# One-hots of the dense tiles: the sources spread over PSUM by TensorE and copied by ScalarE, in place of a broadcast load

## The chip, the cores and the metric

The kernel runs on one core of one Trainium2 chip. The metric is the device time of one launch in microseconds (us); smaller is better. A core has TensorE (PE; its weight loads are PEld), VectorE (DVE), ScalarE (ACT), GpSimd (POOL) and SyncE (SP, which here only issues DMAs), a 128-partition SBUF, and PSUM in 8 banks of 512 float32 per partition.

## The reference, cut to what matters

A graph of 6250 nodes with 32 features and 206250 edges goes through four parts in a row, each followed by a residual and a layernorm: three weighted hops, three spline convolutions with batch norm, a graph Laplacian, and a plain neighbour sum.

```
for _ in range(3): X = segment_sum(w * X[col], row)              # L0: three hops
z   = einsum('nc,kco->nko', x, W)                                # L1, three times
msg = sum_s basis[:, s] * z[src, wi[:, s]]; agg = segment_sum(msg, dst) / cnt
x   = bn(leaky(agg + x @ R + b) + x)
lap = segment_sum(w * (u[col] - u[row]), row)                    # L2
out = segment_sum(x[edge_neighbors[1]], edge_neighbors[0])       # L3
```

The change touches none of this arithmetic. It lies in a preparation stage: before the first part the kernel sorts the edges and writes one-hot matrices to DRAM, with which TensorE later gathers node rows as matrix products.

## The kernel before, in words

`build` runs its stages one after the other, with a barrier of all engines behind each. In order: setup, sorting, `one_hots` (the one-hots by block), `dense_hots` (the stage of this change), and then the hops, the convolutions (which load the table that `dense_hots` writes), the Laplacian and the sum.

`dense_hots` makes, for 882 tiles of 128 edges ("dense tiles"), a matrix that says for each edge which of the 128 lanes and of DB = 7 blocks its source is. WINDOWS = 126 windows of SECTIONS = 7 tiles are worked off in UNITS = 63 units of two windows, that is 14 tiles or 1792 edges a unit. A unit's result is 128 partitions x 2 windows x 7 blocks x 896 edges in fp8. Two slots alternate, for the input `lanes` and for the result `hots`.

- SyncE loads the records of the dense tiles (L1132, 7 DMAs). TensorE turns the last field of each record, the source, so that the edges of a tile lie along a row (L1168, 7 float32 matmuls), ScalarE copies that to SBUF as float16 (L1175), and SyncE stores the rows in the DRAM table `dense_source_rows` (L1134).
- For each unit SyncE loads the unit's 1792 sources from that table into all 128 partitions (L1139, a broadcast). The load of unit u+2 is issued right behind the store of unit u, because it reuses the slot of `lanes`.
- VectorE compares these 1792 values with the lane number of its partition, once for each of the first six blocks (L1214, six instructions a unit). ScalarE makes the seventh block in two steps, a distance (L1186, Abs) and one minus it cut at zero (L1190, Relu), each over 1792 columns.
- SyncE stores the finished unit (L1147, one DMA) when both engines are done with it (`made`, `made_last`). Semaphores `stored0` and `stored1` say that a slot of `hots` may be written again; `lanes0` and `lanes1` that a broadcast has landed.

GpSimd has nothing to do here, and TensorE nothing after its seven matmuls. The order on each engine is the order of the code; nothing else schedules it.

Of the kernel before, what the change touches and what calls it, by code (L numbers as in the profile page):

```python
# [6 lines left out]
F16 = mybir.dt.float16  # L7
# [73 lines left out]
class Memory:  # L81

    def __init__(self, nc, ctx):
# [81 lines left out]
        self.dense_rows = dram("dense_source_rows", [DTILES, P], F16)  # L165
# [942 lines left out]
def dense_hots(nc, mem):  # L1108

    n = SECTIONS * P  # L1110
    room = Room(mem.arena[:, :])
# [6 lines left out]
    far = room(2 * n, BF16).rearrange("p (w n) -> p w n", w=2)  # L1118
# [4 lines left out]
    with semaphores(nc, "dense", "loaded turned copied rows_stored lane_made made far_made made_last lanes0 lanes1 "  # L1123
                                 "stored0 stored1 sp_passed dve_passed act_passed") as s:
        with nc.Block() as block:
# [3 lines left out]
            def _(sp):  # L1129
                dense = mem.dense[0:DROWS, :].rearrange("(p a t) f -> p a (t f)", p=P, a=SECTIONS)  # L1130
                for a in range(SECTIONS):
                    sp.dma_start(source[:, a].rearrange("p t f -> p (t f)"), dense[:, a, :]).then_inc(s["loaded"], 16)  # L1132
                sp.wait_ge(s["copied"], SECTIONS)
                sp.dma_start(mem.dense_rows.rearrange("(a t) e -> t a e", a=SECTIONS),  # L1134
                             rows[0:WINDOWS, :, :]).then_inc(s["rows_stored"], 16)
                sp.wait_ge(s["rows_stored"], 16)

                def load(slot, u):
                    sp.dma_start(lanes[:, slot].rearrange("p w n -> p (w n)"),  # L1139
                                 mem.dense_rows.rearrange("(u t) e -> u (t e)", t=2 * SECTIONS)[bass.ds(u, 1), :]  # L1140
                                 .to_broadcast([P, 2 * n])).then_inc(s[f"lanes{slot}"], 16)
# [8 lines left out]

                load(0, 0)
                load(1, 1)
# [4 lines left out]
                store(0, UNITS - 3)  # L1157
                load(0, UNITS - 1)
                store(1, UNITS - 2)
# [4 lines left out]
            @block.tensor  # L1164
            def _(pe):
                for a in range(SECTIONS):
                    pe.wait_ge(s["loaded"], 16 * SECTIONS)
                    nc.tensor.matmul(mem.ps[0:WINDOWS, a, 0:P], source[:, a, :, FIELDS - 1], mem.ident[:, :],  # L1168
                                     start=True, stop=True).then_inc(s["turned"], 1)

            @block.scalar
            def _(act):
                for a in range(SECTIONS):
                    act.wait_ge(s["turned"], a + 1)
                    nc.scalar.activation(rows[0:WINDOWS, a, :], mem.ps[0:WINDOWS, a, 0:P],  # L1175
                                         ACT.Copy).then_inc(s["copied"], 1)
# [18 lines left out]
                with act.Fori(1, UNITS // 2) as i:  # L1195
                    last(0, 2 * i, i)
                    last(1, 2 * i + 1, i)
                last(0, UNITS - 1, UNITS // 2)

            @block.vector  # L1200
            def _(dve):
# [1379 lines left out]
```

## Time and profile before

| | us |
|---|---|
| median of 3 runs | 10441.78 |
| lowest and highest of them | 10435.03, 10444.29 |
| the profiled execution, its own time | 10440.99 |
| span of the profiled execution | 10439.3 |
| of it, `dense_hots` from its first DMA (3020.7) to its barrier (3509) | 488 |

All figures below are from one profiled execution. "Busy" is the time that an engine was executing; a row with an arrow in brackets names how long the engine sat idle before the instruction, and what released it. Engines overlap, so the busy shares do not sum to the span. Over the whole span PE is busy for 67%, DVE 63%, POOL 59% and ACT 29%; the mean granted TensorE clock is 0.805 of full speed (2.4 GHz).

### The profile page before, as it was taken

The page shows a single profiled execution, that of the slowest core. Times are in us where ns is not written, and L with a number is a line of the kernel's source. Part 1 is how long each engine was busy: PE and PEld are TensorE (multiplying, and loading weights), DVE is VectorE, ACT ScalarE, POOL GpSimd, SP SyncE. Part 2 cuts the span into 40 slices and gives each one's busy share as a digit, 9 for nine tenths or more (in the row PEclk, how much of TensorE's full clock was granted, in tenths as well). Part 3 has the DMA queues.
Part 4 walks back from the last instruction along what each step waited for, and adds up shares of the span by engine and source line. Part 5 has one row for each costly group of instructions (what it writes and reads, how often), then busy time and mean ns, then how long its engine had stood idle before and what let it go on. Part 6 is the DMA issues. An engine that isn't in the chain of part 4 may idle for free. (4 is left out here: it accounts for less than half of the span.)

```text
span 10439.3 us, 282697 instructions
## 1 busy us (share of the span) xinstructions
PE 7016.3 (67%) x100436; PEld 6092.2 (58%) x100436; DVE 6574.0 (63%) x13114; ACT 3067.2 (29%) x6344; POOL 6125.3 (59%) x6504
## 2 busy tenths in 40 slices
PE   3554444435400489878888848888885888885877
PEld 1222222224400489868878848777775888874877
DVE  6665555558729767656666645666654666664666
ACT  1111111136615456532222212222221222221544
POOL 3777777766630255546666645666663666664544
PEclk8665665556555799979999978999996999997988
DMA  4000000024338767643333312333321333330665
GB/s 85 10 11 11 10 11 11 11 80 149 138 128 290 254 229 254 232 142 101 98 101 97 101 31 86 93 94 94 94 74 40 100 98 101 97 101 20 238 209 198
DMA packets 587680, 1127.85 MB, mean 108 GB/s; under 512 B 230280, under 2 KB 436409, under 8 KB 585402
## 3 DMA queue, kind: packets, MB, share of 16 engines
q1 hardware_dynamic: 404110, 1055.24, 30.0%
q0 software_dynamic: 174080, 63.69, 4.1%
q10 hardware_dynamic: 9216, 5.77, 0.3%
q8 instruction: 110, 1.80, 0.1%
q14 instruction: 164, 1.34, 0.0%
HBM read 891.44 MB, written 232.77 MB: 108 GB/s over the span
## 5 line engine op out<-in xcount | busy, mean ns | idle before, releaser
L1778 POOL DMA_INDIRECT arena<-node_table,index_slots x3312 | 3130.1, 945 | 1881.0 <-issue 1007.1
L605 POOL DMA_INDIRECT records_by_block<-arena x1616 | 1549.0, 959 | 634.4 <-issue 502.4
L1260 POOL TENSOR_TENSOR arena<-arena 128x416 f32<-128x416 f32 x980 | 926.5, 945 | 1421.8 <-ACT arena L1356 1421.2
L1319 PE MATMUL ps<-x_parts,arena 128*128 128x32 bf16 x36015 | 1054.1, 176 | 666.0 <-DVE x_parts L1406 634.6
L1319 PEld LDWEIGHTS ps<-x_parts,arena 128*128 128x128 fp8e4 x36015 | 989.7, 96 | 694.3 <-issue 689.6
L1837 PE MATMUL ps<-x_parts,nodes 128*128 128x96 bf16 x18522 | 974.3, 219 | 592.8 <-issue 348.3
L1837 PEld LDWEIGHTS ps<-x_parts,nodes 128*128 128x128 fp8e4 x18522 | 938.7, 106 | 639.5 <-issue 632.4
L1845 PE MATMUL ps<-arena 128*128 128x256 f32 x5292 | 1262.9, 391 | 0.0
L2065 DVE TENSOR_TENSOR arena<-arena,ps 32x12 f32 x1656 | 256.2, 155 | 1363.5 <-DVE arena L2065 1139.4
L1856 PE MATMUL ps<-arena 128*128 128x160 f32 x6624 | 1025.9, 309 | 123.1 <-DVE arena L2049 121.4
L1845 PEld LDWEIGHTS ps<-arena 128*128 128x128 f32 x5292 | 1002.7, 196 | 125.4
L1856 PEld LDWEIGHTS ps<-arena 128*128 128x128 f32 x6624 | 959.9, 196 | 167.8 <-DVE arena L2049 129.5
L1949 ACT ACTIVATE arena<-ps 128x384 f32<-128x384 f32 x828 | 613.5, 841 | 1087.4 <-PE ps L1856 1084.3
L1957 ACT ACTIVATE arena<-ps 128x256 f32<-128x256 f32 x378 | 234.7, 621 | 2343.9 <-PE ps L1845 1608.6
L623 PE MATMUL ps<-arena,ones_bf 1*128 1x392 bf16 (+1 forms) x404 | 174.1, 531 | 1044.7 <-DVE arena L735 998.3
L2027 DVE TENSOR_TENSOR arena<-arena,ps 128x1792 f32<-128x1792 f32 x378 | 763.9, 2021 | 13.0
L1332 PE MATMUL ps<-arena 128*128 128x96 bf16 x12250 | 682.8, 206 | 32.0 <-DVE arena L1424 11.9
L1356 ACT ACTIVATE arena<-arena 128x416 bf16<-128x416 f32 x980 | 526.0, 537 | 600.8 <-DVE arena L1415 486.4
L1415 DVE TENSOR_TENSOR arena<-ps,slot_weight 128x416 f32<-128x416 f32 (+1 forms) x784 | 450.5, 575 | 363.4 <-PE ps L1319 362.9
L623 PEld LDWEIGHTS ps<-arena,ones_bf 1*128 1x128 bf16 x404 | 26.6, 99 | 1060.5 <-DVE arena L722 1060.5
L1424 DVE TENSOR_TENSOR arena<-arena 128x416 bf16<-128x416 f32 x980 | 624.3, 637 | 5.5 <-ACT arena L1363 5.4
L2015 DVE TENSOR_TENSOR arena<-arena,ps 128x1280 f32<-128x1280 f32 x414 | 615.6, 1487 | 14.3
(289 smaller groups left out, 11525.7 us busy)
## 6 DMA issues: line engine op xcount, KB each, us to landing
nodes<-dense_onehots SPq DMA_DIRECT2D x378, 784.0 KB
arena<-onehot_of_dst SPq DMA_DIRECT2D x245, 800.0 KB, 6.2
arena<-onehot_of_src SPq DMA_DIRECT2D x245, 800.0 KB, 4.3
dense_onehots<-nodes SPq DMA_DIRECT2D x63, 1568.0 KB, 6.2
arena<-node_table,index_slots POOLq DMA_INDIRECT x3312
onehot_of_dst<-arena SPq DMA_DIRECT2D x49, 800.0 KB
onehot_of_src<-arena SPq DMA_DIRECT2D x49, 800.0 KB
arena<-basis_factors SPq DMA_DIRECT2D x414, 88.0 KB
```

The lines of the kernel that those rows point to most:

```text
L605: nc.gpsimd.indirect_dma_start(mem.records, bass.IndirectOffsetOnAxis(q.place[:, slot, j:j + 1], 0), q.slot[:, slot, j, :], None).then_inc ...
L1260: nc.gpsimd.tensor_tensor(rest[:, ring, 0:n, :], msg[:, ring, 0:n, :], parts[:, ring, 0:n, 0:C], ALU.subtract).then_inc(s["rest_made"], 1)
L1319: last = nc.tensor.matmul(mem.ps[:, ring, n * C:(n + 1) * C], to_edge[:, slot, t, :], value, start=(part == 0), stop=(part == 2))
L1332: last = nc.tensor.matmul(mem.ps[:, 4 + slot, 0:3 * C], to_node[:, slot, t, :], parts[:, ring, n, :], start=(t == 0), stop=(t == TC - 1))
L1424: v.tensor_tensor(parts[:, ring, 0:n, 2 * C:3 * C], rest[:, ring, 0:n, :], parts[:, ring, 0:n, C:2 * C], ALU.subtract).then_inc(s["parts_m ...
L1778: nc.gpsimd.indirect_dma_start(stage[:, slot, j, :], None, table, bass.IndirectOffsetOnAxis(mem.index[:, slot, j:j + 1], 0)).then_inc(s[f" ...
L1837: last = nc.tensor.matmul(drawn_rows(t, t + 1), hots[:, slot, d, t, :], mem.parts[:, b, :], start=(d == 0), stop=(d == DB - 1))
L1845: last = nc.tensor.matmul(mem.ps[:, 2, 0:DW * KS * KS], left_d[:, slot, t, :, :].rearrange("p k c -> p (k c)"), right_d[:, slot, t, :, :]. ...
L1856: last = nc.tensor.matmul(mem.ps[:, bank, col:col + W * KS * KS], left[:, slot, j, :, :].rearrange("p k c -> p (k c)"), right[:, slot, j, ...
L1949: kept = nc.scalar.activation(out, mem.ps[:, h, 0:half * KS * KS].rearrange("p (n k) -> p n k", k=KS * KS), ACT.Copy)
L2015: v.tensor_tensor(right[:, slot, :, :, :], window[:, slot, :, :].unsqueeze(3).to_broadcast([P, J, W, KS * KS]), factors(slot)[:, :, 0:KS * ...
L2027: v.tensor_tensor(right_d[:, slot, :, :, :], window_d[:, slot, :, :].unsqueeze(3).to_broadcast([P, SECTIONS, DW, KS * KS]), at[:, :, 0:KS ...
```

## The change

The table `dense_source_rows` and all that serves it go: the seven turning matmuls, their copies, the store and the 63 broadcast loads. In their place:

- VectorE once makes a float16 identity and a float16 copy of all 882 sources, edges along the partitions (`all_lanes`, 128 x 882). For each unit it copies the unit's 14 columns into one of two small slots, `unit_lanes` (`prepare`, 128 x 14); it does so for unit u+2 as the first thing in unit u.
- TensorE makes 14 matmuls of 128x128 a unit. The weights are one column of `unit_lanes` repeated 128 times, the moving operand is the identity, so that each partition of PSUM gets the tile's 128 sources in a row. The slots are PSUM banks 0 to 3 and 4 to 7. It waits for `unit_ready` and for `far_made` of the unit two before.
- ScalarE copies the 1792 columns from PSUM to `lanes` in SBUF as float16 (`lanes_ready`, for VectorE), then takes the distance for its own block from PSUM too, then the Relu as before. The copy waits for `made` of the unit two before (VectorE has left the slot of `lanes`), the Relu for the slot of `hots` to be stored.
- VectorE's six comparisons are the same instructions on the same float16 operands in SBUF. SyncE only stores.

```diff
-        self.dense_rows = dram("dense_source_rows", [DTILES, P], F16)
...
-    rows = room(SECTIONS * P, F16).rearrange("p (a e) -> p a e", e=P)
-    lanes = room(2 * 2 * n, F16).rearrange("p (a w n) -> p a w n", a=2, w=2)
+    all_lanes = room(DTILES, F16)
+    unit_lanes = room(2 * T, F16).rearrange("p (a t) -> p a t", a=2)
+    lanes = room(2 * 2 * n, F16).rearrange("p (a n) -> p a n", a=2)
+    ident = room(P, F16)
...
+    def spread_lanes(slot):
+        return mem.ps[:, 4 * slot:4 * slot + 4, :].rearrange("p a n -> p (a n)")
...
-                sp.wait_ge(s["copied"], SECTIONS)
-                sp.dma_start(mem.dense_rows.rearrange("(a t) e -> t a e", a=SECTIONS),
-                             rows[0:WINDOWS, :, :]).then_inc(s["rows_stored"], 16)
-                sp.wait_ge(s["rows_stored"], 16)
-
-                def load(slot, u):
-                    sp.dma_start(lanes[:, slot].rearrange("p w n -> p (w n)"),
-                                 mem.dense_rows.rearrange("(u t) e -> u (t e)", t=2 * SECTIONS)[bass.ds(u, 1), :]
-                                 .to_broadcast([P, 2 * n])).then_inc(s[f"lanes{slot}"], 16)
...
-                with sp.Fori(0, UNITS // 2 - 1) as i:
+                with sp.Fori(0, UNITS // 2) as i:
                     for slot in range(2):
                         store(slot, 2 * i + slot)
-                        load(slot, 2 * i + slot + 2)
...
             @block.tensor
             def _(pe):
-                for a in range(SECTIONS):
-                    pe.wait_ge(s["loaded"], 16 * SECTIONS)
-                    nc.tensor.matmul(mem.ps[0:WINDOWS, a, 0:P], source[:, a, :, FIELDS - 1], mem.ident[:, :],
-                                     start=True, stop=True).then_inc(s["turned"], 1)
+                def spread(slot, u):
+                    pe.wait_ge(s["unit_ready"], u + 1)
+                    if not isinstance(u, int) or u > 1:
+                        pe.wait_ge(s["far_made"], u - 1)
+                    pe.sem_inc(s["pe_passed"], 1)
+                    for t in range(T):
+                        last = nc.tensor.matmul(spread_lanes(slot)[:, t * P:(t + 1) * P],
+                                                unit_lanes[:, slot, t:t + 1].to_broadcast([P, P]), ident,
+                                                start=True, stop=True)
+                    last.then_inc(s["spread"], 1)
...
-                def last(slot, u, k):
-                    act.wait_ge(s[f"lanes{slot}"], 16 * k + 16)
-                    if not isinstance(k, int) or k:
-                        act.wait_ge(s[f"stored{slot}"], 16 * k)
+                def last_block(slot, u, k):
+                    act.wait_ge(s["spread"], u + 1)
+                    if not isinstance(u, int) or u > 1:
+                        act.wait_ge(s["made"], u - 1)
                     if not isinstance(u, int) or u:
                         act.wait_ge(s["made_last"], u)
                     act.sem_inc(s["act_passed"], 1)
-                    nc.scalar.activation(far, lanes[:, slot], ACT.Abs, bias=lane[:, DB - 1:DB],
+                    nc.scalar.activation(lanes[:, slot, :], spread_lanes(slot)[:, 0:2 * n],
+                                         ACT.Copy).then_inc(s["lanes_ready"], 1)
+                    nc.scalar.activation(far, spread_lanes(slot)[:, 0:2 * n], ACT.Abs, bias=lane[:, DB - 1:DB],
                                          scale=-1.0).then_inc(s["far_made"], 1)
+                    if k:
+                        act.wait_ge(s[f"stored{slot}"], 16 * k[0])
                     act.wait_ge(s["far_made"], u + 1)
...
+                v.tensor_copy(ident, mem.ident[:, :]).then_inc(s["lane_made"], 1)
+                dve.wait_ge(s["loaded"], 16 * SECTIONS)
+                v.tensor_copy(all_lanes.rearrange("p (a t) -> p a t", a=SECTIONS),
+                              source[:, :, :, FIELDS - 1]).then_inc(s["lane_made"], 1)
+                dve.wait_ge(s["lane_made"], 2)
+
+                def prepare(slot, u):
+                    v.tensor_copy(unit_lanes[:, slot, :], all_lanes[:, bass.ds(u * T, T)]).then_inc(s["unit_ready"], 1)
 
                 def make(slot, u, k):
-                    dve.wait_ge(s[f"lanes{slot}"], 16 * k + 16)
-                    if not isinstance(k, int) or k:
-                        dve.wait_ge(s[f"stored{slot}"], 16 * k)
+                    dve.wait_ge(s["lanes_ready"], u + 1)
                     dve.sem_inc(s["dve_passed"], 1)
+                    if not isinstance(u, int) or u < UNITS - 2:
+                        prepare(slot, u + 2)
+                    if k:
+                        dve.wait_ge(s[f"stored{slot}"], 16 * k[0])
+                        dve.sem_inc(s["dve_passed"], 1)
                     for d in range(DB - 1):
```

How the instructions stand on VectorE in the body of the loop over pairs of units, before the change (`ISA` and `REGISTER_ALU` are steps of the engine's sequencer; the two rows of `x5` are the rest of a unit's six comparisons):

```order
L1220 ISA
L1214 TENSOR_SCALAR nodes<-arena,nodes 128x2x896 [waits dense_lanes0,dense_stored0]
L1214 TENSOR_SCALAR nodes<-arena,nodes 128x2x896 x5
L1214 TENSOR_SCALAR nodes<-arena,nodes 128x2x896 [waits dense_lanes1,dense_stored1]
L1214 TENSOR_SCALAR nodes<-arena,nodes 128x2x896 x5
L1220 REGISTER_ALU
L1220 COMPARE_AND_BRANCH
```

And the same loop of VectorE in the changed kernel (the comparisons are L1231 there, the small copy of `prepare` is L1220):

```order
L1220 ISA [waits dense_lanes_ready]
L1220 COPY arena<-arena 128x14
L1228 REGISTER_ALU
L1231 TENSOR_SCALAR nodes<-arena,nodes 128x2x896 [waits dense_stored0]
L1231 TENSOR_SCALAR nodes<-arena,nodes 128x2x896 x5
L1220 ISA [waits dense_lanes_ready]
L1220 COPY arena<-arena 128x14
L1231 TENSOR_SCALAR nodes<-arena,nodes 128x2x896 [waits dense_stored1]
L1231 TENSOR_SCALAR nodes<-arena,nodes 128x2x896 x5
L1240 REGISTER_ALU
L1240 COMPARE_AND_BRANCH
```

The six comparisons stay six. In front of each unit's first one stands a small copy now, and the wait for a landed broadcast has become one for ScalarE's copy.

On ScalarE, one unit of the same loop before the change (the second of the pair):

```order
L1186 ACTIVATE nodes<-arena,nodes 128x1792 [waits dense_made_last,dense_lanes1,dense_stored1]
L1188 REGISTER_ALU
L1190 ACTIVATE nodes<-nodes,ones 128x2x896 [waits dense_far_made]
```

And the same unit on ScalarE in the changed kernel:

```order
L1189 ACTIVATE arena<-ps 128x1792 [waits dense_made_last,dense_spread,dense_made]
L1191 ACTIVATE nodes<-ps,nodes 128x1792
L1197 ACTIVATE nodes<-nodes,ones 128x2x896 [waits dense_stored1,dense_far_made]
```

One more instruction of 1792 columns stands in front, two of the three read PSUM, and the wait for the stored slot has moved from the first instruction to the last.

## Rows read from the trace of the kernel before

**Rows 1.** Stretches: engines' busy time, granted PE clock, DMA share, GB/s.

```profile
core 0: us, PE busy (x) PEld busy (x) DVE busy (x) ACT busy (x) POOL busy (x), PEclk, DMA share, GB/s
3021.00:3047.00 26.00, 0.25 (x1) 0.25 (x2) 0.23 (x3) 0.00 (x0) 0.00 (x0) 0.50 0.93 383
3057.00:3504.00 447.00, 0.00 (x0) 0.00 (x0) 405.15 (x378) 225.26 (x126) 0.00 (x0) 0.50 0.80 286
3504.00:3528.00 24.00, 0.00 (x0) 0.00 (x0) 6.53 (x4) 0.00 (x0) 0.00 (x0) 0.50 0.80 227
3528.00:3532.00 4.00, 3.22 (x121) 3.25 (x122) 1.81 (x3) 1.26 (x4) 0.66 (x1) 0.50 0.16 67
```

**Rows 2.** Groups by line: count, busy us, mean ns, idle before, releasers.

```profile
L1214 DVE TENSOR_SCALAR nodes<-arena,nodes 128x1792 fp8e4<-128x1792 f16 x378 | 405.1, 1147 | 76.8 <-DMA arena<-dense_source_rows 76.7
L1186 ACT ACTIVATE nodes<-arena,nodes 128x1792 bf16<-128x1792 f16 x63 | 112.6, 1788 | 216.9 <-DMA arena<-dense_source_rows 216.7
L1190 ACT ACTIVATE nodes<-nodes,ones 128x1792 fp8e4<-128x1792 bf16 x63 | 112.6, 1788 | 7.5
```

**Rows 3.** Timeline, one pair of units: start, us, engine, line, what released it.

```profile
3099.86 12.84 DVE L1214 TENSOR_SCALAR nodes<-arena,nodes 128x1792 fp8e4<-128x1792 f16 x12 [1.32 <-DMA arena<-dense_source_rows]
...
3106.57 0.41 SPq L1147 DMA_DIRECT2D dense_onehots<-nodes  x1
3107.16 0.34 SPq L1139 DMA_DIRECT2D arena<-dense_source_rows  x1
...
3114.02 1.15 DVE L1214 TENSOR_SCALAR nodes<-arena,nodes 128x1792 fp8e4<-128x1792 f16 x1 [1.33 <-DMA arena<-dense_source_rows]
```

**Rows 4.** DMA issues in 3057 to 3490: count, KB each, median us to landing.

```profile
dense_onehots<-nodes SPq DMA_DIRECT2D x61, 1568.0 KB, 6.2
arena<-dense_source_rows SPq DMA_DIRECT2D x61, 448.0 KB, 6.7
```

**Rows 5.** The same view of the last store alone, 3500 to 3508.

```profile
dense_onehots<-nodes SPq DMA_DIRECT2D x1, 1568.0 KB, 5.3
```

**Rows 6.** Timeline from the landed records to the first comparison.

```profile
3046.75 3.69 PE L1168 MATMUL ps<-identity,arena 128*126 128x128 f32 x14 [203.28 <-DMA arena<-dense_records]
...
3050.78 0.36 SPq L1134 DMA_DIRECT2D dense_source_rows<-arena  x1
3053.41 0.81 SPq L1139 DMA_DIRECT2D arena<-dense_source_rows  x2
...
3057.20 1.15 DVE L1214 TENSOR_SCALAR nodes<-arena,nodes 128x1792 fp8e4<-128x1792 f16 x1 [35.97 <-DMA arena<-dense_source_rows]
```

**Rows 7.** Timeline, the last unit.

```profile
3496.70 6.46 DVE L1214 TENSOR_SCALAR nodes<-arena,nodes 128x1792 fp8e4<-128x1792 f16 x6 [1.05 <-DMA arena<-dense_source_rows]
```

**Rows 8.** Timeline of `one_hots`: small VectorE copies, and TensorE's spreading matmuls.

```profile
2612.64 2.93 PE L949 MATMUL ps<-identity_bf,nodes 128*128 128x128 bf16 x26
...
2616.20 0.20 DVE L1053 COPY nodes<-nodes 128x150 bf16 x1
...
2616.30 0.24 DVE L1054 CAST nodes<-arena 128x100 bf16 x1
2616.46 6.82 DVE L1071 TENSOR_TENSOR arena<-nodes,ps 128x6400 fp8e4<-128x6400 bf16 x1
```

**Rows 9.** Groups by line and shape, ScalarE reading PSUM; one strided VectorE copy.

```profile
L1949 ACT ACTIVATE arena<-ps 128x384 f32<-128x384 f32 x828 | 613.5, 841 | 1087.4 <-PE ps L1856 1084.3 <-issue 3.1
L1957 ACT ACTIVATE arena<-ps 128x256 f32<-128x256 f32 x378 | 234.7, 621 | 2343.9 <-PE ps L1845 1608.6 <-PE ps L1875 735.3
L1012 ACT ACTIVATE arena<-ps,lane 128x1024 bf16<-128x1024 f32 x196 | 212.4, 1109 | 209.0 <-PE ps L949 205.0 <-ACT arena L1019 3.8
L1978 ACT ACTIVATE nodes<-ps 98x160 f32<-98x160 f32 x36 | 10.9, 303 | 45.3 <-PE ps L1825 45.3
L1175 ACT ACTIVATE arena<-ps 126x128 f16<-126x128 f32 x7 | 1.9, 277 | 211.5 <-PE ps L1168 211.5
L1089 DVE COPY slot_weight<-arena 128x2450 f32<-128x2450 f32 x1 | 2.3, 2346 | 37.2 <-DMA arena<-records_by_block 37.2
```

More of the change, by code:

```diff
@@ L1110, in dense_hots @@
     n = SECTIONS * P
+    T = 2 * SECTIONS
     room = Room(mem.arena[:, :])
     record = room(DTILES * FIELDS)
[L1113 to L1114 removed]
+    all_lanes = room(DTILES, F16)
+    unit_lanes = room(2 * T, F16).rearrange("p (a t) -> p a t", a=2)
+    lanes = room(2 * 2 * n, F16).rearrange("p (a n) -> p a n", a=2)
+    ident = room(P, F16)
     room = Room(mem.scratch)
@@ L1117, in dense_hots @@
     hots = hots_flat.rearrange("p (a w d n) -> p a w d n", a=2, w=2, d=DB)
-    far = room(2 * n, BF16).rearrange("p (w n) -> p w n", w=2)
+    far = room(2 * n, BF16)
     lane = room(DB)
@@ L1121, in dense_hots @@
     UNITS = WINDOWS // 2
-    with semaphores(nc, "dense", "loaded turned copied rows_stored lane_made made far_made made_last lanes0 lanes1 "
-                                 "stored0 stored1 sp_passed dve_passed act_passed") as s:
+    def spread_lanes(slot):
+        return mem.ps[:, 4 * slot:4 * slot + 4, :].rearrange("p a n -> p (a n)")
+    with semaphores(nc, "dense", "loaded lane_made unit_ready spread lanes_ready far_made made made_last "
+                                 "stored0 stored1 sp_passed dve_passed act_passed pe_passed") as s:
         with nc.Block() as block:
@@ L1165, in _ @@
             def _(pe):
-                for a in range(SECTIONS):
-                    pe.wait_ge(s["loaded"], 16 * SECTIONS)
-                    nc.tensor.matmul(mem.ps[0:WINDOWS, a, 0:P], source[:, a, :, FIELDS - 1], mem.ident[:, :],
-                                     start=True, stop=True).then_inc(s["turned"], 1)
+                def spread(slot, u):
[8 more added lines that the diff above has]
+                    last.then_inc(s["spread"], 1)
+                spread(0, 0)
+                spread(1, 1)
+                with pe.Fori(1, UNITS // 2) as i:
+                    spread(0, 2 * i)
+                    spread(1, 2 * i + 1)
+                spread(0, UNITS - 1)
             @block.scalar
             def _(act):
[L1173 to L1176, printed above, removed]
                 act.wait_ge(s["lane_made"], 1)
-                def last(slot, u, k):
-                    act.wait_ge(s[f"lanes{slot}"], 16 * k + 16)
-                    if not isinstance(k, int) or k:
-                        act.wait_ge(s[f"stored{slot}"], 16 * k)
+                def last_block(slot, u, k):
+                    act.wait_ge(s["spread"], u + 1)
+                    if not isinstance(u, int) or u > 1:
+                        act.wait_ge(s["made"], u - 1)
                     if not isinstance(u, int) or u:
@@ L1213, in make @@
                     for d in range(DB - 1):
-                        ins = v.tensor_scalar(hots[:, slot, :, d, :], lanes[:, slot], lane[:, d:d + 1], None,
-                                              ALU.is_equal, saturate=False)
+                        ins = v.tensor_scalar(hots[:, slot, :, d, :],
+                                              lanes[:, slot, :].rearrange("p (w n) -> p w n", w=2), lane[:, d:d + 1],
+                                              None, ALU.is_equal, saturate=False)
@@ L1216, in make @@
                     ins.then_inc(s["made"], 1)
-                make(0, 0, 0)
-                make(1, 1, 0)
-                with dve.Fori(1, UNITS // 2) as i:
-                    make(0, 2 * i, i)
-                    make(1, 2 * i + 1, i)
-                make(0, UNITS - 1, UNITS // 2)
+                prepare(0, 0)
+                prepare(1, 1)
+                make(0, 0, None)
+                make(1, 1, None)
+                with dve.Fori(1, UNITS // 2 - 1) as i:
+                    make(0, 2 * i, [i])
+                    make(1, 2 * i + 1, [i])
@@ L1226 @@
+                make(0, UNITS - 3, [UNITS // 2 - 1])
+                make(1, UNITS - 2, [UNITS // 2 - 1])
+                make(0, UNITS - 1, [UNITS // 2])
 HOP = ("x_loaded split_steps x_ready loaded_edge0 loaded_edge1 loaded_node0 loaded_node1 gathered multiplied "
```

22 lines of the change are left out of this document (8 added, 14 removed).

## The prediction

> **What bounds the kernel now.** The page of the whole run is no guide here: the change stays inside one stage of some 488 us, so I read that stage alone. First the table of stretches [rows 1]. Between 3057 and 3504 VectorE is busy for 405 of 447 us, ScalarE for 225, TensorE and GpSimd for nothing, the DMA engines for 0.80. VectorE is near its limit but not at it. Then the groups by line [rows 2]: all of VectorE's idle time, 76.8 us, is released by one thing, the landing of a broadcast from `dense_source_rows`. 36.0 us of that lie before the first comparison [rows 6], the other 40.8 inside the loop. ScalarE waits for the same loads, which costs nothing, as it has time to spare.
>
> The timeline of one pair of units shows how the wait comes about [rows 3]. A run of twelve comparisons takes 12.84 us without a gap, the thirteenth comes 1.32 us later, so a pair takes 14.16 us. The first unit of the pair ends at 3106.32 (half of the run: 12.84 - 0.08 of overlap, over 12, is 1.063 us a comparison and 6.38 a unit). SyncE issues its store at 3106.57 and behind it, at 3107.16, the load for the unit that reuses the slot; this load lands after 6.7 us [rows 4], at about 3113.9, and the comparison starts at 3114.02. So the chain that sets the loop is: unit done, 0.25 us to the store's issue, 0.6 to the load's issue, 6.7 to landing: 7.7 us, while the other unit covers only 6.4. The load moves 448 KB and takes longer than the 1568 KB store in front of it, since it queues behind it.
>
> **The change, part by part.** The sum is made against the profiled execution, 10440.99 us (span 10439.3 and 1.7 around it); the median of the runs shown, 10441.78, is 0.8 above it.
>
> *The loop on VectorE.* From the first comparison at 3057.20 [rows 6] to the end of the last, 3496.70 + 6.46 = 3503.16 [rows 7], it takes 445.96 us. The 378 comparisons at 1.063 are 401.9 us, and they stay, with the same operands. What is added is the small copy of 128x14 in front of 61 of the 63 units. The nearest rows are the two small copies at the same kind of place in `one_hots` [rows 8]: L1053 (128x150) is followed after 0.10 us, L1054 (128x100, an address from a register as here) after 0.16. From below the copy could cost nothing, if the step hid in the overlap of its neighbours; from above all of L1054's 0.24 and two steps of the sequencer that do not hide, some 0.09 each by the same 0.10 pitch, 0.42 in all. I take 0.13, the middle of the two starts: 61 x 0.13 = 7.9 us. The loop becomes 401.9 + 7.9 = 409.8, a unit 6.51, and 36.2 us are saved.
>
> The Trainium skill, VectorE: DVE Perf Modes, section on the TRN2 errata, speaks against small instructions: each one out of SBUF pays a fixed time whatever its width, there with a measured fixed term of about 150 cycles at 0.96 GHz. By that the copy costs an estimated 0.17 us and the 61 of them 10 us instead of 8; the starts in rows 8 lie at and below it.
>
> *What is late next.* Three things could hold VectorE in the load's place. (a) The store of the slot: issued 0.25 us after the unit's end, it lands after 6.2 us with a load behind it [rows 4] and after 5.3 with nothing behind it [rows 5]. The change leaves each store alone in the queue, so 5.3 is the nearer row: 5.6 us after the unit's end, against 6.38 + 0.13 of the other unit. Even 6.2 gives 6.45, just hidden. The price if the cover is gone is half of what it is late, per unit. (b) ScalarE. Copy from PSUM: 277 ns for 128 columns (L1175) and 26 ns more for 32 more (L1978), 0.81 ns a column [rows 9], so 277 + 1664 x 0.81 = 1.62 us. The distance, from PSUM too: 1109 at 1024 columns (L1012), + 768 x 0.81 = 1.73 in place of 1.79. Relu 1.79 [rows 2]. With 0.3 for three starts 5.4 us a unit, against 6.51. The far bound is the strided copies L1949 and L1957: (841 - 621) / 128 = 1.72 ns a column, which gives 3.14 + 2.43 + 1.79 + 0.3 = 7.7. I take the near rows, as L1175 and L1012 are the same instruction over contiguous columns. (c) The order on ScalarE. Its Relu of unit u now waits for the stored slot, 5.6 us after the end of unit u-2 (call that 0), and ends at 7.5; behind it stands the copy for u+1, done at 9.2; VectorE wants it at 13.0. Slack 3.8 us, 2.9 if the store takes 6.2.
>
> *TensorE.* 26 such matmuls take 2.93 us at low clock [rows 8], 14 of them some 1.7, in a gap of a whole unit; hidden. Without cover the price would be the same 1.7 once, at the start. The granted clock is 0.50 in this stage and until 3532 [rows 1], which is the lower of its two levels, 1.2 GHz; behind this stage TensorE idles for 24 us anyway, so I expect nothing from its new activity. At most the 4 us at half clock would shrink by 2.
>
> *The start.* Before: records landed at 3046.75, then turning, copies, a store, a broadcast, first comparison at 3057.20: 10.45 us [rows 6]. After: the strided float16 copy of 882 columns, by L1089's 2346 ns for 2450 some 0.9 [rows 9]; two small copies 0.3; 14 matmuls 1.7; ScalarE's copy 1.6; four hand-overs and a last small copy, 0.6. Together 5.1, so 5.3 saved. Bounds: 3.5 (no hand-overs, fast clock) to 10.45 (no gain). The records' load itself is unchanged, and so is the end, where the last store already has nothing behind it [rows 5].
>
> *Sum:* 36.2 + 5.3 = 41.5 us. 10440.99 - 41.5 = 10399.5, against the median some 10400.
>
> **Rivals.**
> *The small copy is not cheap.* VectorE's sequencer now meets two waits and two register steps a unit where it had one wait. If nothing of it hides, a unit is 6.38 + 0.42 = 6.80 and the loop 401.9 + 25.6: saved 18.5 + 5.3, time 10418. For it: each step is serial code on one engine. Against: L1054 with the same kind of address starts its successor after 0.16 [rows 8].
> *The wait moves to the store.* If the landing of the store takes 7.4 us after its issue, a pair is 6.46 + 0.25 + 7.4 = 14.1 as before, and only the start is gained: 10436. For it: the DMA engines are busy for 0.80 of the stage. Against: 6.2 with more traffic, 5.3 with less [rows 4, 5].
> *ScalarE becomes the bound.* The mechanism is the price of a PSUM column. If the wide reads went at the 1.72 ns of L1949 and L1957, a unit would take 7.7 us on ScalarE, and VectorE would wait for `lanes_ready` each time: 63 x 7.7 = 485, 39 more than now, less the 5.3 of the start: about 10475, slower. It decides from 6.51 us a unit on and makes the kernel slower from 7.08 (445.96 / 63, a bit more with the start's gain). For it: the two busiest PSUM readers of the kernel are that slow. Against: they write with a stride, and L1012 at 1024 columns isn't slow [rows 9].
> *The stage gains and the rest loses.* A DRAM table of 882 x 128 x 2 bytes goes, and the tables behind it move. Nothing in the trace prices that. The three runs before spread over 9 us; if twice that were lost elsewhere the time would be 10420.
>
> **How the numbers follow.** Forecast, VectorE's own work sets the loop, 0.72, by itself 10391 to 10411 (copy between 0 and 0.25 us, start within 2, runs within 5); dear small copy 0.11; wait for the store 0.06; loss elsewhere 0.06; ScalarE 0.05. The range 10388 to 10423 takes in the forecast, most of the dear copy and half of the loss elsewhere. About 0.2%, or 21 us, is what a measurement of this kernel tells from no change, so the border is 10421. Faster: 0.72 and most of the dear copy and half of the loss elsewhere, 0.84. Same: the store and what is left, 0.11. Slower: 0.05.
>
> **What would show it.** Right: VectorE's comparisons run on through the stage with 6.5 us from unit to unit, no idle time released by ScalarE or a DMA; ScalarE's copy takes 1.6 us and its distance 1.7; the stores land after some 5.3; the first comparison starts 5 us after the records land; stages behind this one take what they took. Wrong: VectorE idle in front of its first comparison of each unit, with ScalarE's copy or the store named as its releaser, more than 0.2 us around the small copy, or comparisons that take longer than 1147 ns while ScalarE reads PSUM and writes SBUF.

## The result, and the profile after

| | before | after |
|---|---|---|
| median | 10438.41 (4 runs) | 10302.33 (4 runs) |
| lowest and highest | 10433.19, 10444.29 | 10297.90, 10306.36 |
| profiled execution, its span | 10440.99, 10439.3 | 10301.28, 10299.6 |
| mean granted TensorE clock | 0.805 | 0.812 |
| packets of queue q14 (VectorE's instructions) | 164 | 69 |

The kernel is 136 us faster, a ratio of 0.9869 [0.9852, 0.9886]. The forecast was 10400, the range ended at 10388: the sign is right, the size is not, by a factor of three. The spans differ by 139.7 us, and the first question is where. Both traces are cut at the same instructions: the first load of the hops (`in_x`) for the end of `dense_hots`, and the starts of the first and last matmul of each convolution's gather.

| stretch | before | after | difference |
|---|---|---|---|
| up to the first load of the hops | 3514.11 | 3468.10 | -46.0 (of it 1.2 already ahead of the stage) |
| first convolution | 1376.8 | 1379.7 | +2.9 |
| second convolution | 1471.2 | 1372.9 | -98.3 |
| third convolution | 1375.0 | 1379.9 | +4.9 |
| the rest | | | -3.2 |

**The stage itself** did what was planned. The groups by line of the changed kernel, 3019 to 3470 (count, busy us, mean ns, idle before and its releasers):

```profile
L1231 DVE TENSOR_SCALAR nodes<-arena,nodes 128x1792 fp8e4<-128x1792 f16 x378 | 406.1, 1217 | 0.0
L1197 ACT ACTIVATE nodes<-nodes,ones 128x1792 fp8e4<-128x1792 bf16 x63 | 112.7, 1788 | 72.1 <-DMA dense_onehots<-nodes 71.8
L1191 ACT ACTIVATE nodes<-ps,nodes 128x1792 bf16<-128x1792 f32 x63 | 110.1, 1747 | 0.0
L1189 ACT ACTIVATE arena<-ps 128x1792 f16<-128x1792 f32 x63 | 104.8, 1663 | 221.9 <-PE ps L1166 212.4 <-ACT nodes L1197 6.2
L1220 DVE COPY arena<-arena 128x14 f16 (+1 forms) x63 | 14.6, 234 | 3.7 <-ACT arena L1189 3.6
```

Of the 76.8 us that VectorE idled in this stage [rows 2], the 40.8 inside the loop are gone. Ahead of the first unit it still waits 25.05 us for the records (the row of L1215 below) and 3.7 us for ScalarE's first copy, in place of 36.0. ScalarE waits 71.8 us for stores, the wait that moved to its Relu, and behind the first unit VectorE waits neither for ScalarE nor for a DMA. One unit in the loop, by the timeline (start, us, engine, line, idle before):

```profile
3069.63 0.17 DVE L1220 COPY arena<-arena 128x14 f16 x1
3069.70 6.47 DVE L1231 TENSOR_SCALAR nodes<-arena,nodes 128x1792 fp8e4<-128x1792 f16 x6
...
3070.86 1.66 ACT L1189 ACTIVATE arena<-ps 128x1792 f16<-128x1792 f32 x1
...
3075.37 1.79 ACT L1197 ACTIVATE nodes<-nodes,ones 128x1792 fp8e4<-128x1792 bf16 x1 [1.21 <-DMA dense_onehots<-nodes]
3076.07 0.18 DVE L1220 COPY arena<-arena 128x14 f16 x1
```

These rows show a unit of 3076.07 - 3069.63 = 6.44 us, and comparisons that start 0.07 us behind the small copy. The start of the stage, from the landed records on:

```profile
3045.18 1.17 DVE L1215 CAST arena<-arena 128x882 f16<-128x882 f32 x1 [25.05 <-DMA arena<-dense_records]
...
3046.71 3.15 PE L1166 MATMUL ps<-arena 128*128 128x128 f16 x28 [204.54 <-DVE arena L1220]
3048.47 1.66 ACT L1189 ACTIVATE arena<-ps 128x1792 f16<-128x1792 f32 x1 [212.42 <-PE ps L1166]
...
3050.36 6.46 DVE L1231 TENSOR_SCALAR nodes<-arena,nodes 128x1792 fp8e4<-128x1792 f16 x6
```

That is 5.2 us to the first comparison, against 10.45 [rows 6]. From there the loop takes 406.1 us, to 3456.5.

**The second convolution** runs the same code on the same data in both kernels. Its stretch in the view by windows (length, then busy time and count of PE, PEld, DVE, ACT, POOL, then PE clock, DMA share, GB/s), before first:

```profile
6307.00:7778.00 1471.00, 1239.49 (x12479) 1150.09 (x12480) 946.92 (x1629) 325.71 (x744) 935.13 (x992) 0.93 0.32 94
```

The row of the instruction queue q14 in the DMA view of the same stretch (packets, MB, share):

```profile
q14 instruction: 99, 0.81, 0.2%
```

And the changed kernel, by windows, and then its q14:

```profile
6263.00:7636.00 1373.00, 1193.75 (x12485) 1106.03 (x12486) 947.15 (x1629) 326.10 (x744) 934.79 (x991) 0.97 0.34 100
```

```profile
q14 instruction: 5, 0.04, 0.0%
```

VectorE, ScalarE and GpSimd are busy for the same time with the same counts, so no instruction of theirs became cheaper; the engines idled less. What differs is that before, 99 packets of instructions were fetched for VectorE, and after, 5. The waits of VectorE in the two stretches (what waits <- what for: us, times, longest), before:

```profile
DVE arena L2065 <- issue: 117.4, 59, 3.9
DVE arena L2024 <- issue: 57.3, 19, 3.2
```

After, where the same two lines are L2087 and L2046:

```profile
DVE arena L2087 <- issue: 39.8, 22, 2.8
DVE arena L2046 <- issue: 8.1, 19, 0.5
```

"issue" is idle time in which the engine waited for nothing that the profile shows. After the change these two lines lost 127 us less of it; 98 of that reached the end of the stretch. Both lines stand in one loop, to whose start VectorE returns 19 times in each convolution (the count of L2024). The 99 packets are 95 more than the 4 of a convolution that isn't slow: five for each return. By their times in the trace, four of the five start within 10 us, and the fifth stands alone, in the middle between two such groups.

### The profile page after: what moved, and what is told of

Its sections match the earlier page's. It is cut to its first block and busy times, and to the rows that moved or that the text cites. A ratio compares the mean times of both kernels' runs of the same rounds, so it can differ in the third digit from the quotient of the medians.

```text
span 10299.6 us, 284734 instructions
## 1 busy us (share of the span) xinstructions
PE 7073.0 (69%) x101304; PEld 6135.5 (60%) x101304; DVE 6575.6 (64%) x13179; ACT 3161.7 (31%) x6400; POOL 6126.4 (59%) x6504
## 5 line engine op out<-in xcount | busy, mean ns | idle before, releaser
L1859 PE MATMUL ps<-x_parts,nodes 128*128 128x96 bf16 x18522 | 943.4, 216 | 541.6 <-issue 346.9
L1859 PEld LDWEIGHTS ps<-x_parts,nodes 128*128 128x128 fp8e4 x18522 | 908.3, 104 | 588.4 <-issue 581.3
L2087 DVE TENSOR_TENSOR arena<-arena,ps 32x12 f32 x1656 | 255.9, 155 | 1322.0 <-DVE arena L2087 1169.1
```

The source lines that it names most:

```text
L1859: last = nc.tensor.matmul(drawn_rows(t, t + 1), hots[:, slot, d, t, :], mem.parts[:, b, :], start=(d == 0), stop=(d == DB - 1))
```

## The theory

A packet of q14 is 0.81 MB / 99 = 8192 bytes. An instruction is 64 bytes in the built program, so a packet is a block of 128 instructions. The body of the loop has 285 instructions on VectorE, counted in the same program. Such a body lies over three blocks of 128 for most places of its first instruction, and over four for 28 places of 128 (285 - 257). My theory: where it lies over three, the blocks stay on the engine and a pass fetches nothing; where it lies over four, they are fetched anew at each return, which costs 98 / 19 = 5.2 us a return. The change adds 31 instructions to VectorE's program ahead of the convolutions. It shifts all three loops by 31, and so took the second one out of the bad places.

Rival theories: the DRAM tables moved (the table `dense_source_rows` is gone), which makes the convolutions' loads faster; or the stage's new work on TensorE and ScalarE does something that lasts. Neither needs VectorE's code to move.

Most experiments below insert N small instructions at the start of VectorE's part of `dense_hots`, where it waits some 25 us for the records anyway. They start 0.06 us apart, so that even the 225 of the second experiment end before the records land:

```diff
+                for k in range(N):
+                    v.tensor_scalar(pad[:, k:k + 1], mem.lane[:, 0:1], 0.0, None, ALU.add)
```

## The experiments

### The kernel before, with 31 more instructions on VectorE

N = 31, in the kernel before, and nothing of the change.

> The kernel before, with 31 more tiny VectorE instructions (each writes one unused column) at the start of the stage, while VectorE waits for the records anyway. 31 is the number of instructions by which the change lengthens VectorE's program; so every later VectorE loop lies where it lies in the changed kernel. Theory P (position: in the second convolution of the kernel before, VectorE's loop of 285 instructions lies so that its code is fetched anew in each pass, which costs 98 us): the second convolution falls from 1471 to 1373 us, the fetch packets in it from 99 to about 5, the stage itself stays as before (loop 446 us), total 10440 - 95 = about 10343. Theory T (the DRAM tables moved when one was taken away): nothing changes, 10440. Theory E (the other engines' programs, TensorE's or SyncE's, grew or shrank): nothing changes, 10440.

Measured: 10355.90 (10353.10 to 10362.30) beside 10438.16 of the kernel before, 0.9919 [0.9903, 0.9936]. The second convolution took 1378.3 us. The row of q14 in it, and then the waits of the same two lines, L2068 and L2027 here:

```profile
q14 instruction: 5, 0.04, 0.0%
```

```profile
DVE arena L2068 <- issue: 44.1, 22, 3.7
DVE arena L2027 <- issue: 8.1, 19, 0.5
```

Thirty-one instructions that compute nothing of use make the kernel before 82 us faster. It is the 93 us of the second convolution, less 2.3 and 8.0 that the first and the third took more; these two are most of the 13 us by which the expectation was too low. The packets fell from 99 to 5 as in the changed kernel. Nothing of the change's work on TensorE and ScalarE is in this kernel, and all its DRAM tables stand where they stood, so neither rival is needed for the gain.

### The changed kernel, with 225 more instructions

N = 225, which with the 31 of the change makes 256, two whole blocks: every loop behind stands at the same place in its block as before the change.

> The changed kernel, with 225 tiny VectorE instructions in the same idle place: 31 + 225 = 256, so that all later VectorE loops lie, modulo 256 instructions, where they lie in the kernel before. Theory P with a period of 256 instructions: the second convolution goes back to 1471 us with some 99 fetch packets, the stage keeps its gain of 45, total about 10302 + 98 = 10400. Theory T and E: 10302, second convolution 1373. If the period is another one, the second convolution stays at 1373 too, and e1 and e3 have to tell.

Measured: 10391.05 (10387.04 to 10398.67), 0.9955 [0.9938, 0.9971]. The second convolution is back at 1469.6 us. Its row of q14:

```profile
q14 instruction: 99, 0.81, 0.2%
```

So this is the change by itself, with the code where it was: 47 us less than before. And it is 89 us slower than the changed kernel, though the added instructions filled nothing but idle time at the start of the stage, as its timeline shows:

```profile
3020.45 13.46 DVE L1213 TENSOR_SCALAR nodes<-lane 128x1 f32<-128x1 f32 x221 [0.19 <-issue]
...
3046.90 1.17 DVE L1218 CAST arena<-arena 128x882 f16<-128x882 f32 x1 [12.43 <-DMA arena<-dense_records]
```

### The changed kernel, with 58 more

N = 58. It was meant to put one of the loops at a bad place.

> The changed kernel with 58 such instructions: now VectorE's loop of the FIRST convolution starts at 137 modulo 256, where the second convolution's loop starts in the kernel before, and the second at 226. Theory P: first convolution 1380 + 98 = about 1478 us with about 99 fetch packets in it, second and third as in the changed kernel (1373, 1380), total about 10400. Theory T and E: 10302, no convolution slow. A theory that the second convolution is special by its data or its place in time: the first stays at 1380.

### The changed kernel, with the DRAM table kept

```diff
+        self.dense_rows = dram("dense_source_rows", [DTILES, P], F16)
...
+                sp.dma_start(mem.dense_rows[0:P, :], lanes[:, 0, 0:P]).then_inc(s["loaded"], 16)
+                sp.wait_ge(s["loaded"], 16 * SECTIONS + 16)
```

The table stands where it stood, and one small store at the end of the stage uses it. VectorE's program is untouched.

> The changed kernel with the DRAM table of the sources allocated again, in its old place, so that the tables behind it have the addresses of the kernel before; one DMA of 128x128 float16 values at the end of the stage writes to it (2 to 3 us). Theory P: 10302 + 3 = about 10305, second convolution 1373. Theory T: the second convolution goes back to 1471, total about 10400. VectorE's program is as in the changed kernel.

Measured: 10310.68 (10307.10 to 10311.52), 0.9876 [0.9859, 0.9892]; the convolutions 1381.2, 1377.2 and 1381.3. All fast with the tables at their old places: the table theory falls. The profiled execution is 10.1 us longer than the changed kernel's. 7 of them are the scatter of the three convolutions by a few us each, and 3 lie ahead of the first comparison. The added store costs about 1 us: the end of the stage behind the last comparison takes 12.4 us here, 11.6 in the changed kernel.

### Where the bad places lie: 37, 22 and 50 more

The first kernel, N = 37, puts, by the corrected count, the first loop at place 48, where the second stands before the change, and no other at a bad one if blocks of 256 count.

> The changed kernel with 37 tiny VectorE instructions in the idle place. 37 puts the first convolution's loop at 48, the second's at 116, the third's at 182. Theory P: the first convolution takes about 1380 + 95 = 1475 us with some 99 fetch packets, the others 1373 to 1383; total about 10302 + 95 = 10397. A theory that only the second convolution can be slow, or that what e2 undid was something else: all three fast, 10302.

Measured: 10483.78 (10477.10 to 10489.32) beside 10438.85, 1.0042 [1.0028, 1.0056]. The first convolution went slow as expected, 1470.5 us, but the third too, 1471.2. The third by windows, and its q14:

```profile
7998.00:9470.00 1472.00, 1239.69 (x12488) 1150.51 (x12489) 947.67 (x1629) 326.14 (x745) 935.69 (x992) 0.93 0.32 94
```

```profile
q14 instruction: 99, 0.81, 0.2%
```

Its place is 182 in blocks of 256, and 54 in blocks of 128. So blocks of 128 count, as the size of the packets says. The changed kernel, with its whole gain in the stage, is 45 us slower here than the kernel before.

The Trainium skill, Runtime: NRT & Kernel Launch, section Instruction fetch mechanics, has the kind of thing: an engine holds a window of its code, and a branch taken to a target outside the window stalls it for a fetch. It gives refills of 16 KiB (256 instructions) and room for two of them. By an estimate from that the bad places would be 28 of 256, and this kernel some 10397 with one slow loop; the packets of 8192 bytes and the third convolution here decide for blocks of half that size.

The other two probe the edges. If the bad places are 28 in a row, and 48 and 54 among them, 33 and 61 can't both be bad nor both good, and the same holds for 39 and 67. N = 22 puts the three loops at 33, 101 and 39:

> The changed kernel with 22 tiny VectorE instructions. e5 made the first AND the third convolution slow (starts 48 and 182, which is 54 modulo 128), so the period is 128 instructions, and the slow starts so far are 48 and 54, the fast ones 9, 11, 17, 19, 69, 75, 79, 85, 108, 114 and 116 (all modulo 128). Theory W: the loop of 285 instructions is fetched anew in each pass when it lies over four blocks of 128 instructions and not when it lies over three; of the 128 places, 285 - 257 = 28 in a row are such. Then the starts here, 33 (first convolution), 101 (second) and 39 (third), and those of e10 must agree: if 33 is slow here, 61 is fast in e10, and the reverse; if 39 is slow here, 67 is fast there, and the reverse. The second convolution (101) is fast. Total 10302 + 95 for each slow one. A window of another width breaks these pairs.

Measured: 10396.45 (10392.13 to 10400.66) beside 10443.59, 0.9957 [0.9937, 0.9976]; 1378.7, 1376.1 and 1470.7 us. N = 50 puts them at 61, 1 and 67:

> The changed kernel with 50 tiny VectorE instructions: starts 61 (first convolution), 1 (second) and 67 (third) modulo 128, each 28 behind a start of e9. Theory W: exactly one of 33 and 61 is slow, and exactly one of 39 and 67; the second is fast. Total 10302 + 95 for each slow one.

Measured: 10400.84 (10397.26 to 10403.99), 0.9959 [0.9939, 0.9978]; 1469.4, 1379.5 and 1376.4. All convolutions of these and the other kernels, by the place of the loop's first instruction (its number in VectorE's program without labels, modulo 128):

```
fast, 4 or 5 packets, 1373 to 1383 us: 1 9 11 17 19 33 | 67 69 75 79 85 101 108 114 116
slow, 99 packets, 1469 to 1471 us:     39 48 54 61
```

In each pair exactly one is slow. The slow places begin at one of 34 to 39, and a row of 28 from any of these fits every point. The points alone say that the bad row is 23 to 33 places long; the 28 is the theory's. If block 0 began at the first instruction of the program, the bad row would begin at 100. By the theory some 64 instructions more stand ahead of it; no run shows what they are.

### The kernel before, with its loads issued earlier

This and the next two go at the stage. Four slots for `lanes` instead of two, so that a load no longer waits for the unit whose slot it takes, and N = 55 to keep the convolutions at fast places (79, 19, 85).

```diff
-    lanes = room(2 * 2 * n, F16).rearrange("p (a w n) -> p a w n", a=2, w=2)
+    lanes = room(4 * 2 * n, F16).rearrange("p (a w n) -> p a w n", a=4, w=2)
...
+                    for j in range(4):
+                        store(j % 2, 4 * i + j)
+                        load(j, 4 * i + j + 4)
```

> The kernel before with four slots for the broadcast sources in place of two, so that the load of unit u+4 is issued behind the store of unit u and has three units to land; its traffic stays, TensorE and ScalarE work as before. 55 tiny VectorE instructions at the start put the convolutions' loops at 79, 147 and 213, away from 48. Theory L (the loop was held by the chain store, load, landing alone): the loop falls from 446 to 63 x 6.38 = 402 us, VectorE without idle time in it though every store lands after 6.2; the start keeps its 10.4; with the convolution's 95 the total is about 10440 - 44 - 95 = 10300. Theory D (the DMA engines, at 0.80, were the bound and the change won by taking 28 MB of traffic away): VectorE now waits for the store, the loop stays at 430 to 446, total about 10330 to 10345.

Measured: 10313.40 (10306.64 to 10316.38), 0.9877 [0.9860, 0.9893]. VectorE's group by line, and then the DMA issues in the loop (KB each, median us to landing):

```profile
L1222 DVE TENSOR_SCALAR nodes<-arena,nodes 128x1792 fp8e4<-128x1792 f16 x378 | 404.5, 1148 | 38.6 <-DMA arena<-dense_source_rows 32.9 <-DMA dense_onehots<-nodes 5.4 <-issue 0.2
```

```profile
dense_onehots<-nodes SPq DMA_DIRECT2D x59, 1568.0 KB, 6.2
arena<-dense_source_rows SPq DMA_DIRECT2D x58, 448.0 KB, 6.7
```

The load still takes 6.7 us, and VectorE no longer waits for it but once, 32.9 us ahead of the first unit. The loop shrank from 445.96 to 410.1 us (3057.43 to 3467.54). So the late issue of the load cost 36 of the 44 us that the loop before took beyond its 401.9 of comparisons, with the traffic of the broadcast unchanged. The loop is 8 us longer than expected: 5.4 of them are now waits for the store, at most 0.2 us in each of 27 units, since the store with a load behind it takes 6.2 us and is just not hidden. Against the 10355.9 of the first experiment, which has the same stage as before and fast convolutions too, it is 42.5 us; between the profiled executions the stage accounts for 36 us, and the scatter of the convolutions for 5.5.

### The changed kernel, with ScalarE copying twice

```diff
+                    nc.scalar.activation(again[:, slot, :], spread_lanes(slot)[:, 0:2 * n], ACT.Copy)
```

> The changed kernel with ScalarE's copy made twice a unit, the first time to a buffer that nobody reads. By the trace of the changed kernel ScalarE's starts are 1.56 behind a copy, 1.65 behind the distance, 1.9 behind the Relu: 6.7 to 6.8 us a unit with two copies against VectorE's 6.45. If the margin on ScalarE is what it seems (1.3 us), the loop goes to 63 x 6.7 = about 425 us, VectorE waits for ScalarE's copy, total about 10320. If ScalarE has more room (overlap of the two copies): 406 and 10302.

Measured: 10331.33 (10326.71 to 10336.69), 0.9894 [0.9877, 0.9910]. The timeline of one unit:

```profile
3152.92 1.66 ACT L1190 ACTIVATE arena<-ps 128x1792 f16<-128x1792 f32 x1 [0.20 <-ACT nodes L1199]
3154.48 1.66 ACT L1191 ACTIVATE arena<-ps 128x1792 f16<-128x1792 f32 x1
...
3156.40 0.18 DVE L1222 COPY arena<-arena 128x14 f16 x1 [0.26 <-ACT arena L1191]
```

Now VectorE waits for ScalarE in front of its small copy, 20.7 us in all, and ScalarE turns round in 6.86 us (its next unit starts at 3159.78). The loop takes 435.1 us, 29 more than in the changed kernel, as much as the medians differ. The expectation of 425 and 10320 was some 10 too low, as it had 6.7 us a unit. The second copy starts 1.56 us behind the first, so with one copy ScalarE would need an estimated 5.30 us of the 6.45: a margin of 1.15 us a unit, beyond which ScalarE is the bound.

### The changed kernel, with the small copy on GpSimd

`prepare` moves from VectorE to GpSimd, which is idle here; N = 8 makes up for it in VectorE's program, so that the convolutions stay where they are.

```diff
+            @block.gpsimd
+            def _(pool):
...
+                        pool.wait_ge(s["spread"], 2 * i + slot + 1)
+                        pool.sem_inc(s["sp_passed"], 1)
+                        prepare(slot, 2 * i + slot + 2)
```

> The changed kernel with the small copy of 128x14 (prepare) moved from VectorE to GpSimd, which is idle in this stage; 8 tiny VectorE instructions keep all later loops of VectorE where they are in the changed kernel. If the small copies cost VectorE what the trace says (406.1 - 401.9 = 4.2 us in all): loop 402, total about 10298. If GpSimd's writes hinder VectorE, or its hand-over comes late: comparisons longer than 1.063 us from start to start, or VectorE idle for ScalarE's copy, loop 406 or more.

Measured: 10366.26 (10358.41 to 10368.10), 0.9929 [0.9913, 0.9946]: 64 us slower than the changed kernel, to save 4.3. In the profiled executions, 57 us apart, the loop takes 451.2 us in place of 406.1, which is 45 of them; the other 12 lie ahead of the stage, which begins at 3031.15 here and at 3019.48 in the changed kernel, and no run shows why. The groups by line, and then the timeline at one place:

```profile
L1244 DVE TENSOR_SCALAR nodes<-arena,nodes 128x1792 fp8e4<-128x1792 f16 x378 | 402.8, 1146 | 52.4 <-ACT arena L1205 52.4
L1139 POOL COPY arena<-arena 128x14 f16 (+1 forms) x63 | 296.4, 4716 | 172.4 <-PE ps L1182 137.6 <-DVE arena L1233 34.8
```

```profile
3139.50 26.64 DVE L1244 TENSOR_SCALAR nodes<-arena,nodes 128x1792 fp8e4<-128x1792 f16 x25
...
3142.91 23.42 POOL L1139 COPY arena<-arena 128x14 f16 x2 [4.34 <-PE ps L1182]
...
3166.34 3.15 PE L1182 MATMUL ps<-arena 128*128 128x128 f16 x28 [18.34 <-POOL arena L1139]
...
3168.26 0.20 POOL L1139 COPY arena<-arena 128x14 f16 x1 [1.93 <-PE ps L1182]
```

The same 14 columns take GpSimd 0.20 us when VectorE is quiet. The first of the two copies in the row of 3142.91 takes 23.3, while VectorE runs comparisons back to back; it ends when VectorE runs out of input, at 3166.14. VectorE starves GpSimd, GpSimd starves TensorE, and that comes back to VectorE as 52.4 us of waiting. But not every copy is held so long. The one before it, in the same unbroken run of comparisons, took 1.02:

```profile
3137.55 1.02 POOL L1139 COPY arena<-arena 128x14 f16 x1 [3.63 <-PE ps L1182]
```

Of the 63 copies, 12 took 23.2 to 23.3 us, 12 took 0.64 to 1.02, about the rest of one comparison, and 39 took 0.2. The two kinds of held copies alternate; what decides between them stays open. The Trainium skill, SBUF — State Buffer, section Who interferes with whom, names a pair of ports that VectorE and GpSimd share, held by one of them exclusively, for a whole instruction. The copies of 0.64 to 1.02 us agree with that. Those of 23 us are longer than any one comparison: they were held across 22 of them.

## Why the prediction was wrong, by its own steps

**The failed step is the sum itself, by a missing term.** It ends "36.2 + 5.3 = 41.5 us" and puts what lies behind the stage at nothing. The prediction put that as "stages behind this one take what they took", and as a rival, "The stage gains and the rest loses", with the moved DRAM tables as its mechanism. Nothing was lost there; 98.3 us were gained in the second convolution, by 31 more instructions in VectorE's program, which do the same in the kernel before, where the stage is as it was. The runs show it from both sides: the 31 alone give 82 us [0.9903, 0.9936], and 225 more take 89 back. Tables at their old places change nothing.

The trace of before could have told. It has three convolutions of the same code, and the table of stretches above shows one of them at 1471 us beside 1377 and 1375, with 99 instruction packets to their 4. I never compared them, as the stage alone seemed to be touched. Whoever had seen that would have known that the kernel carries a loss of 95 us outside the stage. That a shift of VectorE's code can lift it, or double it, took the experiments.

**The steps inside the stage held, with small errors.**
- The bound before: the issue of the load behind the finished unit. The run with four slots shows it: the loop went from 445.96 to 410.1.
- The loop after: predicted 409.8, measured 406.1. The 378 comparisons kept their pitch of 1.063 us. The small copy cost 0.07 us of VectorE's time, not 0.13 (1.135 from the comparison ahead of it to the one behind it, less 1.063): 61 x 0.07 = 4.3 us instead of 7.9. By the estimate from the fixed term in the Trainium skill, VectorE: DVE Perf Modes, section on the TRN2 errata, it would have been 0.17 and 10.
- The start: predicted 5.1 us, measured 5.2. The float16 copy of 882 columns took 1.17, not 0.9.
- The store: predicted 5.3 us to landing, measured 5.3 (61 of them). VectorE never waited for it.
- ScalarE: predicted 1.62, 1.73 and 1.79 us, measured 1.66, 1.75 and 1.79; 5.4 us a unit predicted, 5.30 from the run with two copies. The strided rows taken as the far bound, 1.72 ns a column, don't apply to contiguous reads.
- TensorE: 14 matmuls in 1.65 us (predicted 1.7), at the granted clock of 0.50 all through the stage, the lower of its two levels. The clock behind the stage gained nothing: it was low until 3492, 24 us behind the stage's end, and until 3532 before, 18 us behind it [rows 1]. In the stretch that follows it is 0.96.

```profile
3050.00:3457.00 407.00, 100.74 (x854) 86.24 (x854) 406.20 (x439) 319.50 (x189) 0.00 (x0) 0.50 0.60 245
...
3488.00:3492.00 4.00, 3.98 (x98) 4.00 (x99) 2.15 (x4) 1.91 (x5) 2.01 (x3) 0.50 0.59 209
3492.00:3496.00 4.00, 4.00 (x128) 3.86 (x125) 2.92 (x6) 2.16 (x6) 2.41 (x3) 0.96 0.17 26
```

Together the stage gave 46.0 - 1.2 = 44.8 us against 41.5. With the code at its old place the whole kernel gained 47 us (10391.05 against 10438.16).

**The rivals.** A dear small copy: no, 0.07 us. The wait moves to the store: not on VectorE, though ScalarE waits 71.8 us in its slack, and in the run with four slots a trace of it appears. ScalarE as the bound: not here, but only 1.15 us away. Loss elsewhere: a gain instead, and the moved tables that the rival named have no part in it.

**What stays open.** Where a convolution is fast it still takes anything from 1373 to 1383 us, in no order that follows the place; that is most of why, for example, the first experiment fell 13 us short. The time ahead of the stage scatters too: the records' first load starts at 3019.48 in the changed kernel, at 3025.43 with 50 more instructions and at 3031.15 with the copy on GpSimd. What the engine keeps of its code, and why four blocks cost five packets a return, was read only from the packets; one block fetched ahead would explain the fifth, and was not tested. Loops of another length weren't tried either.

## What to carry to other kernels

When code is added or removed on an engine, the loops behind it on the same engine move against the blocks in which its code is fetched; compare the instruction queue's packets and the "issue" idle time of each later loop in both traces before giving the time to the change. A time that differs among passes of the same code in one trace is a loss that may go, or a second one that may come, with any edit; here it was worth twice the edit, so two versions should be compared with the later loops at the same place (here the second experiment: filled to 256 instructions, two whole blocks). For VectorE as it is here, a loop body of up to 257 instructions can't lie over four blocks; by this theory it would be safe at any place.

## What the runs showed of the hardware that I had not expected

- A loop of 285 instructions on VectorE runs free of fetches at 15 places seen, and at 4 places seen fetches five packets of 8192 bytes and loses some 5 us at each return.
- A copy of 128x14 on GpSimd, 0.20 us by itself, took 23 us in 12 of 63 cases and 0.64 to 1.02 in 12 others, while VectorE ran comparisons back to back.
- Between back-to-back comparisons a copy of 128x14 costs VectorE 0.07 us.
- In the changed kernel, where VectorE never pauses in the loop, the recorded length of a comparison grows from 1147 ns at the start of the stage to 1286 at its end, while the starts stay 1.063 us apart; where VectorE waits a little in each unit (ScalarE copying twice), it stays at 1148. The mean of 1217 in the row of L1231 is this, and no slower comparison. The prediction had named a longer record as a sign of being wrong, and it would have misled.
